# A transformer block with modulated attention and a ternary FFN: another order of the setup, and the batch loop written out

## The diff under test

In the setup ACT copies the latents out of PSUM before it takes the |gate| sums, and the START list is reordered: the first query rotation comes ahead of the first gate rounding, the second half of the modulation (W 2) stands between the row maxima, and the sums of |up| are gone from the list. Those four sums are taken by ACT inside group 0 of batch 0, after the exponentials 2, 4, 8 and 10, with their means and thresholds in group 1; their scratch tile is another one. The load of the modulation's last third is issued ahead of that of the up weights. The hardware loop over batches 1 and 2 is replaced by a Python loop, so that these batches are written out with constant waits, and the `alone` increments, one between waits in many places, are gone. All other numbers are unchanged.

```diff
 HIGH_AFTER = 4
 OUT_BANK = (4, 5, 3, 0)
 UP_FIRST = 5
+UP_SUMS = (2, 4, 8, 10)
 UP_AFTER = {0: (5,), 3: (6,), 4: (7, 8), 7: (9, 10)}
 ROW_BANK = (6, 7, 1, 2)
-START = [("g", 0), ("X", 0), ("s", (1, 0)), ("Y", 0), ("g", 1), ("W", 1), ("s", (1, 1)), ("g", 2), ("Q", 3), ("s", (1, 2)),
-         ("g", 3), ("s", (1, 3)), ("H", 0), ("D", 0), ("D", 1), ("X", 1), ("s", (2, 0)), ("D", 2), ("s", (2, 1)),
-         ("D", 3), ("Y", 1), ("s", (2, 2)), ("D", 4), ("s", (2, 3)), ("M", 0), ("B", 1), ("W", 2), ("R", 1), ("G", 0),
-         ("B", 2)]
+START = [("X", 0), ("Y", 0), ("B", 0), ("s", (1, 0)), ("g", 0), ("W", 1), ("s", (1, 1)), ("g", 1), ("Q", 3),
+         ("s", (1, 2)), ("g", 2), ("s", (1, 3)), ("g", 3), ("H", 0), ("D", 0), ("D", 1), ("X", 1), ("B", 1), ("D", 2),
+         ("D", 3), ("W", 2), ("Y", 1), ("D", 4), ("R", 1), ("M", 0), ("G", 0)]
...
     stage_c, _ = place("stage_c", (P, KC, 2 * D), at=top[0])
+    junk_c, _ = place("junk_c", (P, KC * I // 4), BF16, at=top[0] + 2 * P * 4)
     ut_sb, _ = place("ut_sb", (P, TC, 2 * D))
     mrow_c, _ = place("mrow_c", (P, D), at=top[0])
...
-        if ic >= 1:
+        if ic == 0:
+            dve.wait_ge(su_bit, 15)
+        else:
             dve.wait_ge(up_tern, ic)
...
     def batches(eng, batch):
 
         batch(0, True, True)
-        with eng.Fori(1, B - 1) as b:
+        for b in range(1, B - 1):
             batch(b, True, False)
         batch(B - 1, False, False)
...
             load_q(0, 0)
-            sp.dma_start(up_raw[:], wu.rearrange("(k p) n -> p k n", p=P)).then_inc(su_w[2], 16)
             sp.wait_ge(su_wqps, 2)
             sp.dma_start(stage_c[:], wmod_v[:, :, 4 * D:6 * D]).then_inc(su_stage[2], 16)
+            sp.dma_start(up_raw[:], wu.rearrange("(k p) n -> p k n", p=P)).then_inc(su_w[2], 16)
             load_q(0, 1)
...
 
                 u = b * G + g
                 pool.wait_ge(e_done, u * N_S + p * (N_S // 2) + S_END[kc] - N_S // 2)
-                alone(pool)
                 edge = p_of(kc, 2 * p, 2)[:, :, 0:P]
                 pool.affine_select(out=edge, in_=edge, compare_op=ALU.is_ge, fill=0.0, base=0,
...
                         copy_abs(b, g + 2, X_BANK[2])
                     for i in range(N_S):
                         exps(b, g, i)
+                        if first and g == 0 and i in UP_SUMS:
+                            sums(2, UP_SUMS.index(i))
                         if i == 1 and g > 0:
                             max_row(b, g, 1, MT_BANK[1])
                         if i == 5 and g + 1 < G:
...
                 q = flat.shape[1] // 4
                 if 4 * n + i >= 1:
                     act.wait_ge(su_sum, 4 * n + i)
-                act.activation(junk[:, 0:q], flat[:, i * q:(i + 1) * q], ACT.Abs,
+                act.activation((junk, junk, junk_c)[n][:, 0:q], flat[:, i * q:(i + 1) * q], ACT.Abs,
                                accum_out=bit[:, 4 * n + i:4 * n + i + 1]).then_inc(su_sum, 1)
...
             act_rows(act, 0, 0, 4)
             act_rows(act, 0, 1, 6)
-            sums(0, 0)
-            sums(0, 1)
             act_latents(act, 0, 4)
-            sums(0, 2)
-            sums(0, 3)
             queries(0)
+            for i in range(4):
+                sums(0, i)
             act.wait_ge(su_const, 64)
             act_latents_t(act, 0, 4)
...
                         elif kind == "D" and g + 1 < G:
+                            if first and g == 1 and i == 0:
+                                pe.wait_ge(d_red, (u + 1) * N_RED - 2)
+                                weight_sum(2)
+                            elif first and g == 1 and i == 1:
+                                pe.wait_ge(su_bit, 11)
                             if i < 2 and g > 0:
                                 pe.wait_ge(d_red, (u + 1) * N_RED - (0, 2)[i])
...
                 pe.wait_ge(su_sum, 4 * n + 4)
                 for j in range(TC):
-                    m = pe.matmul(ps[j * KVR:(j + 1) * KVR, 0, n * 4:n * 4 + 4], ones[:], bit[:, 4 * n:4 * n + 4],
+                    m = pe.matmul(ps[j * KVR:(j + 1) * KVR, 3 * (n // 2), n * 4:n * 4 + 4], ones[:], bit[:, 4 * n:4 * n + 4],
                                   start=True, stop=True)
                 m.then_inc(su_sumps, 1)
...
             absorb(1)
             pe.wait_ge(su_modall, 1)
             absorb(2)
-            weight_sum(0)
             pe_latents_t(pe, 0, 4)
...
                 elif kind == "B":
-                    if i == 2:
-                        pe.wait_ge(su_bit, 6)
+                    if i == 1:
+                        pe.wait_ge(su_bit, 1)
                     weight_sum(i)
-            pe.wait_ge(su_bit, 11)
+            pe.wait_ge(su_bit, 6)
             batches(pe, batch)
...
                 dve.wait_ge(tern_done, ONE + g)
+                if g == 0:
+                    dve.wait_ge(su_bit, 10)
                 dve.tensor_scalar(below_p[:], raw, bit[:, 22:23], None, ALU.is_lt).then_inc(below_done, 1)
...
+                    if first and g == 1:
+                        thresholds(2)
                     if g + 1 < G:
                         for k in range(N_MAX):
...
             latents()
-            thresholds(0)
             dve_key_low(dve, 0, 4)
             dve.wait_ge(tab_in, 32)
...
                     piece(0, kind, i, pair)
-            dve.wait_ge(su_bit, 15)
             batches(dve, batch)
```

More of the change, by code:

```diff
@@ L221, in adaln_block @@
     su_stair = sem("su_stair")
-    waits_passed = sem("waits_passed")
     x_in = sem("x_in")
@@ L286, in adaln_block @@
     from_one = [x2_done, y_done, yp_done, y_out, in_done, gw_used, g_done, below_done, tern_done]
-    def alone(eng):
-        eng.sem_inc(waits_passed, 1)
     x_v = x.rearrange("b (t p) d -> b p t d", p=P)
@@ L392, in root @@
             linked()
-            alone(dve)
             for t in range(TC):
@@ L502, in load_q @@
                     sp.wait_ge(lo_done, (u - 1) * 2)
-                    alone(sp)
                     sp.wait_ge(abs_done, u + 1)
-                    alone(sp)
                     spread(g, 0, 4)
                 sp.wait_ge(rsum, u * 2 + 1)
-                alone(sp)
                 spread(g, 1, 0)
@@ L1344, in thresholds @@
                 dve.wait_ge(su_sumps, n + 1)
-                dve.tensor_reduce(bit[:, 12 + n:13 + n], ps[:, 0, n * 4:n * 4 + 4], AX.X, ALU.add).then_inc(su_bit, 1)
+                dve.tensor_reduce(bit[:, 12 + n:13 + n], ps[:, 3 * (n // 2), n * 4:n * 4 + 4], AX.X, ALU.add).then_inc(su_bit, 1)
                 dve.wait_ge(su_bit, n * 5 + 1)
```

## The computation

```python
# B, S, D = 4, 512, 512; 32 heads; I = 1376
def _bitlinear(x, w):                       # w_gate, w_up, w_down
    scale = jnp.mean(jnp.abs(w))
    q = jnp.round(jnp.clip(w / (scale + EPS), -1.0, 1.0))
    return x @ (q * scale).T

mod = (_silu(L0_c) @ L0_wmod).reshape(B, 6, 1, -1)
sa, ca, ga, sb, cb, gb = (mod[:, i] for i in range(6))
ga = (2 * (ga >= 0) - 1) * jnp.maximum(jnp.abs(ga), 0.25)
gb = (2 * (gb >= 0) - 1) * jnp.maximum(jnp.abs(gb), 0.25)
h = _layernorm(x) * (1 + ca) + sa
x = x + ga * attention(h)    # latent q of rank 128, latent kv of rank 32, 64 rotary
                             # columns, causal softmax, output projection wo
h = _layernorm(x) * (1 + cb) + sb
x = x + gb * down(gate(h) * up(h))          # three bitlinears
```

## Where the time went without the edit

| | |
|---|---|
| median of 3 runs | 1109.76 us (1109.63 to 1110.13) |
| the profiled execution's own time | 1112.67 us |
| its span in the profile | 1110.8 us |
| PE busy | 1032.5 us (93%) |
| DVE busy | 665.6 us (60%) |
| ACT busy | 458.1 us (41%) |
| POOL busy | 386.5 us (35%) |

### Profiler output for the unedited kernel

How to read it: one execution, slowest core, us unless ns; L and a number is a source line. 1 busy time by engine, 2 the same in 40 slices (tenths; PEclk the granted TensorE clock), 3 DMA queues, 4 the chain that set the end, 5 groups by cost and what they waited for, 6 DMA issues and landing times.

```text
span 1110.8 us, 18636 instructions
## 1 busy us (share of the span) xinstructions
PE 1032.5 (93%) x5904; PEld 690.0 (62%) x5904; DVE 665.6 (60%) x1917; ACT 458.1 (41%) x848; POOL 386.5 (35%) x436
## 2 busy tenths in 40 slices
PE   4758999989999999999999999999999999999897
PEld 3525555554876666664777566664777666664685
DVE  2566788794755566674735566664735666653422
ACT  1444554531421455551432365652332465550421
POOL 2123564430220555640220555550211555640101
PEclk9769999889999999999999999999999999999999
DMA  9693432410020421220021322210010421210000
GB/s 287 247 262 80 126 83 70 145 42 1 10 30 17 89 58 31 59 78 1 10 30 22 86 49 40 56 49 32 10 29 10 96 53 35 58 39 1 11 1 38
DMA packets 32498, 68.58 MB, mean 62 GB/s; under 512 B 4520, under 2 KB 7592, under 8 KB 31312
## 3 DMA queue, kind: packets, MB, share of 16 engines
q1 hardware_dynamic: 30096, 58.45, 21.1%
q10 hardware_dynamic: 2304, 8.91, 2.4%
HBM read 37.71 MB, written 4.21 MB: 38 GB/s over the span
## 4 chain that ended last, share of the span: by engine, by line
PE 50%; issue 12%; POOL 2%; DMA 2%; DVE 2%; ACT 1%; SPq 0%; POOLq 0%; ACTq 0%; DVEq 0%
PE ps L1060 8%; PE ps L873 6%; PE ps L897 5%; PE ps L864 5%; PE ps L898 5%; PE ps L905 5%; PE ps L899 5%; PE ps L912 4%; PE ps L1087 4%; PE ps L960 2%; DMA raw<-st 1%; POOL h_lo L466 1%; DMA qh<-mrow_sb 1%; PE ps L880 1%; DVE inter L1310 0%
## 5 line engine op out<-in xcount | busy, mean ns | idle before, releaser
L1207 DVE CUSTOM_DVE_ANT_0 ps<-ps,mask 128x512 f32<-128x512 f32 (+3 forms) x512 | 236.9, 522 | 103.5 <-PE ps L873 97.1
L732 ACT ACTIVATE pts<-ps 128x512 f32<-128x512 f32 (+2 forms) x384 | 197.2, 524 | 124.3 <-PE ps L899 117.1
L626 POOL TENSOR_SCALAR_AFFINE_SELECT pts<-pts 128x256 f32<-128x256 f32 x256 | 102.5, 411 | 233.2 <-ACT pts L732 232.7
L897 PE MATMUL ps<-qh,k_hi 128*128 128x512 f32 (+2 forms) x384 | 175.3, 457 | 4.6 <-DMA qh<-mrow_sb 1.9
L617 POOL TENSOR_TENSOR ql<-raw,qh 96x1024 fp32r<-96x1024 f32 x64 | 152.8, 2408 | 31.7 <-ACT qh L719 31.7
L898 PE MATMUL ps<-qh,k_lo 96*128 96x512 f32 (+2 forms) x384 | 139.8, 364 | 0.0
L899 PE MATMUL ps<-ql,k_hi 96*128 96x512 f32 (+2 forms) x384 | 138.8, 362 | 0.0
L873 PE MATMUL ps<-k_hi,qh 96*128 96x512 f32 (+3 forms) x512 | 119.6, 338 | 9.5 <-ACT qh L719 7.1
L960 PE MATMUL ps<-g_sb,ut_sb 128*128 128x512 f32 x256 | 112.7, 594 | 2.6 <-DVE ut_sb L1225 2.6
L873 PEld LDWEIGHTS ps<-k_hi,qh 96*128 96x128 f32 x512 | 87.0, 192 | 38.6 <-issue 20.8
L864 PE MATMUL ps<-qnT,wq_sb 128*128 128x512 f32 x192 | 104.2, 633 | 5.6 <-DVE bit L1345 2.6
(11 more groups left out here) (153 smaller groups left out, 1559.1 us busy)
## 6 DMA issues: line engine op xcount, KB each, us to landing
raw<-st SPq DMA_DIRECT2D x96, 256.0 KB, 4.2
wo_g<-wo ACTq DMA_DIRECT2D x8, 1024.0 KB, 4.6
x_sb<-x SPq DMA_DIRECT2D x4, 1024.0 KB, 5.3
stage<-wmod SPq DMA_DIRECT2D x2, 2048.0 KB, 14.0
x_res<-x SPq DMA_DIRECT2D x4, 1024.0 KB, 5.2
out<-ut_sb SPq DMA_DIRECT2D x16, 256.0 KB, 2.0
gate_raw<-wg SPq DMA_DIRECT2D x1, 2752.0 KB, 11.0
up_raw<-wu SPq DMA_DIRECT2D x1, 2752.0 KB, 15.1
```

The lines of the kernel that those rows point to most:

```text
L732: act.activation(p_of(kc, h0, nh), ps_of(kc, nh, i % 3), ACT.Exp, scale=SCALE).then_inc(e_done, 1)
L897: pe.matmul(o, k_hi[:, k], qh[:, h0:h0 + nh, kc * P:], start=True, stop=False)
L1207: dve.tensor_tensor_reduce(ps[:, bank, off:off + n], ps[:, bank, off:off + n], mask[:, S - n:S], 1.0, NEG, ALU.add, ALU.max, mt[:, h * TC ...
```

## Expected

After the setup TensorE was taken to bound the kernel (93% busy), so gains lie in its waits. Setup -6, up sums +1.5 and loop -5.5 took 1109.8 to 1099.8 us; predicted 1100 us, within 1093 to 1107.

## Timing with the edit

The kernel now needs 1.4% less time.

The changed kernel takes 1094.88 us (median of 4 runs, 1091.56 to 1095.91), against 1109.95 us (1109.63 to 1110.57) for the kernel before on the same chip: 0.9858 of its time (the means compared), 95% interval 0.9837 to 0.988. The median is 15.1 us less. The profiled execution itself took 1095.91 us.

A forecast was written before the change was run, and what follows sets the result against it.

The forecast's parts named there:

- The setup starts batch 0 about 6 us earlier: Setup before batch 0, which began at 84.96 us: 4 us from earlier maxima plus at most 2 us from modulation and threshold wait.
- the chain of latents, rotation and row maxima: Setup: earlier latents, query projections and rotation put the first row maximum, at 62.85 us before, 4 us earlier.
- the modulation that no longer stands alone at the setup's end: End of setup: 5.18 us of modulation and most of a 2.60 us threshold wait move among the maxima, winning at most 2 us.
- 3 us for the latents: Setup: the latents' copy, at 35.53 us behind two sums, runs some 3 us earlier when put first, as do the query projections.
- 2 us for the first rotation: Setup: the first rotation no longer stands behind a gate rounding, about 2 us more for the transfer of the rotated queries.
- The first maximum: Setup on VectorE, behind all four gate roundings: the first row maximum, at 62.85 us before, comes 4 us earlier.
- Four |up| sums in group 0 give 1.5 us back: Group 0 of batch 0: four up sums of 1.35 us among ScalarE's exponentials cost 1.5 us of the 6 gained.
- The loop gives 5.5 us: Batches 1 and 2 written out: the 3.7 us jump back goes and each looped batch gains 1.0 us in its groups; 5.5 us.
- 1.0 us in the groups of each looped batch: Batches 1 and 2: eight groups take 129.5 and 129.4 us in the loop, 128.5 written out, so each gains 1.0 us.
- the jump back: Between batches 1 and 2: 252.6 us between first groups against 248.9 for batches 2 and 3; writing out removes 3.7 us.
- The danger named: Written-out batches 1 and 2: fetching new instructions holds TensorE 10 us and setup gains nothing, giving 1115.8 us; chance of slower 0.03.

## Review

### Why the forecast of 1100 us was near, and where the other 5 us came from

The main cause of the 15.1 us is twofold: the changed setup starts batch 0 about 6 us earlier, and batches 1 to 3 take 7.0 us less with the hardware loop over batches 1 and 2 written out and the `alone` increments (one semaphore increment between waits) deleted. With the setup changed and the loop kept the kernel took 1102.45 us against 1109.65; with the loop then written out and the increments deleted as well it took 1094.88. By these times the setup is worth 7.2 us and the loop with the increments 7.6.

The forecast of 1100 us was 5 us too high, in three parts: 1.5 us charged for four sums that cost nothing visible, 1.5 us by which the loop gave more, and some 2 us that no run assigns. Its range of 1093 to 1107 us held in spite of the first two.

**The setup starts batch 0 about 6 us earlier: right in size, and in its parts within about 1 us.** The first score starts at 79.47 us instead of 85.52. The forecast gave 4 us to the chain of latents, rotation and row maxima and at most 2 us to the modulation that no longer stands alone at the setup's end. With the modulation put back behind the maxima the first score started at 81.48 us: 4.0 and 2.0. That the parts agree so closely is partly luck, since the modulation took 6.16 us there, most of it at half clock, against 5.18 in the kernel before and 3.63 in the changed one. The forecast also counted 3 us for the latents and 2 us for the first rotation at the transfers of the rotated queries; they were issued at 47.68 us instead of 52.57, 4.9 us earlier.

The first maximum, which the forecast put 4 us earlier, moved by 2.2 us in the changed kernel and by 4.2 us (62.85 to 58.62 us) with the setup alone changed. The difference is VectorE's last rounding of the gate weights, which took 3.79 us in the one and 1.65 in the other. GpSimd was subtracting at that time. The Trainium skill ("SBUF — State Buffer", section "SBUF: two separate sides") says that a VectorE instruction with two SBUF inputs and a GpSimd instruction that reads SBUF exclude each other for a whole instruction; that rounding has two, and the traces agree: in the changed kernel it began at 56.96 us, 0.01 us behind GpSimd's subtraction, and took 3.79 us; with the setup alone changed, and with the latents copied late, it began 0.07 and 0.08 us ahead of it and took 1.65. With the modulation put back and with the four |up| sums cut short it began 0.03 and 0.04 us ahead and still took 3.83 and 3.85 us, so below some 0.05 us the recorded starts do not tell which of the two is held up. Neither the forecast nor the change reckoned with this; it falls one way or the other by hundredths of a microsecond.

The late first maximum is not seen at the first score, 79.47 us against 79.78 us with the early one. In the execution with the early maximum the granted clock was 0.59 between 65 and 70 us and the modulation took 4.83 us, in the other 0.94 and 3.63. Another pair of executions with the modulation among the maxima went the same way (3.63 us with the long rounding, 5.09 with the short one). Why the clock was better behind the longer wait, no run took apart.

**Four |up| sums in group 0 give 1.5 us back: wrong, they cost nothing visible.** Cut to 16 columns each, which leaves out the mean of |up| and 4.5 us of ScalarE's work, they left the kernel at 1094.29 us, and batch 0 took 175.2 us from first score to last group against 174.6. TensorE's products waited for none of ScalarE's exponentials in the first two groups of the changed kernel: ScalarE's slack between them took all four sums.

**The loop gives 5.5 us: right in mechanism, too small.** From the first group of batch 1 to the last of batch 3 the time fell from 630.0 to 623.0 us; the loop alone makes 6.1 of it, the deleted increments 1.0 (623.9 us with them, 622.9 without). The forecast counted 1.0 us in the groups of each looped batch (measured 0.9 and 0.8) and 3.7 us for the jump back, which is 5.7 and not the 5.5 that it used; a slip of 0.2 us. The mis-sized term is the jump. It was priced by comparing batch 1 with batch 2, and there nearly all of the difference lies in the FFN stretch, 123.1 us in batch 1 and 119.5 in batch 2. But that stretch of batch 2 itself still ran in the loop, with the increments; written out without them it takes 118.6 us, and that of batch 1 118.5. The yardstick was 0.9 us too long, and it was wanted twice: once for each batch. Some 0.5 us of each 0.9 is the increments', since written out with them the two stretches took 119.0 and 119.1 us.

**What the jump costs.** Just after it TensorE stood still for 1.89 us with nothing that it waited for ("issue"), and then ran at half clock: two query products took 2.07 us instead of 1.02. In both kernels that kept the loop the pause and the half clock are there (1.89 and 2.3 us), in the six traces with that place written out neither is. The mean granted clock of 0.93 over the 25 us around it means some 3.5 us at the lower level, 1.2 GHz, for work that otherwise runs at 2.4, so the pause of 1.9 us came with some 1.7 us more. That is two executions of two; a pause of the same length elsewhere was not followed by half clock each time, as is told below, so the second part of the price may not be paid in every execution. The Trainium skill ("Runtime: NRT & Kernel Launch", section "Instruction fetch mechanics") says that instructions are fetched ahead in sequence only and that a taken jump to a far target stalls on a fetch; the pause agrees, though no run here took fetching apart from the rest of the jump.

**The danger named, that straight code must be fetched afresh and holds TensorE up for 10 us: it did not happen.** Written out, batches 1 and 2 have their groups in 128.6 us each, as batch 3 always had (128.5 to 128.7), with no pause marked issue at the batch boundary.

**What is left.** Setup and loop make 13.0 us of the spans. The rest of the difference between the two profiled executions is mainly a piece of batch 0, 177.8 us before and 174.6 after. It does not belong to the change: with the old setup and the loop written out that piece took 174.7 and 174.9 us. The kernel before had one more stretch at half clock there (granted clock 0.86 against 0.93 between 200 and 250 us), and its profiled execution was 2.9 us above its own median. The remaining 2 us of the 15.1 are of the size by which executions of one kernel differ (1091.56 to 1095.91 us for the changed one), and no run assigns them. The parts measured against the kernel before do not add up well either. With the old setup, the loop written out took 1105.96 us with the increments and 1099.96 without, the last 10.0 us under the kernel before on the same chip, where the same step behind the changed setup gave 7.6. Of the 6.0 us between the two, 1.0 can be traced to the increments; the rest lies in a transfer in the setup that landed 2.7 us later and in a stretch at half clock. In the execution with the late transfer a 1 MB load on another queue was issued 0.1 us behind it, in the one without 0.5 us behind it. No run varied that alone, and why both losses fell on one side stays open.

### What to carry to other kernels

A hardware loop around a long, tight body can be paid for at the jump, here with 1.9 and 2.3 us of pause, and again in the clock behind it; when a jump is priced from a trace, the stretch it is compared with must be one that really ran outside the loop. A setup's gain is read at the first instruction that starts the steady work, not at a stage in the middle of the chain: here the first maximum moved by 2.2 us in one execution and by 4.2 in another, and the start by 6.0 and 5.7. Where the executions of one kernel differ by 3 us, cut the traces at the same instructions and compare the pieces; two pieces carried the result here and the others showed what was only scatter.

### What the runs showed of the hardware that was not expected

- Stretches at half clock come and go in the same code. Between batches 0 and 1 one instruction order took 124.0, 124.1, 123.7 and 123.6 us in four kernels and 122.2, 121.9, 122.1 and 122.1 in four others; all eight show the same wait of TensorE for VectorE there, 1.9 us, and in the first four the clock then fell to its lower level for a while (0.91 in the mean of 20 us), in the others it did not (1.00). So the same pause is followed by half clock in one execution and not in the next.
- Three transfers of 256 KB with the same issue times (52.4 to 54.2 us), just ahead of large weight loads, had their last one land 6.3 us after its issue in one execution and 9.0 us in another. A 1 MB load on ScalarE's queue followed the last of them at 54.31 us where it landed late, at 54.68 us where it did not (and at 55.08 us in the kernel before, which issued the last transfer at 54.4 us and had it land after 6.3 us). Three executions do not show that this is the cause. In the changed kernel they are issued 4.9 us earlier, at 47.68 us and well ahead of those loads, and the copy that uses them did not wait.
